# Steps 14 and 15 of a transformer layer interleaved, two late FFN tiles as one sum, and a reordered last step

## The chip, the cores and the metric

The kernel runs on one core of one Trainium2 chip. The metric is the device time of one execution in microseconds (us). A core has five engines with instruction queues of their own, which meet only through semaphores: TensorE (PE, matrix products; its weight loads are shown as PEld), VectorE (DVE), ScalarE (ACT), GpSimd (POOL) and SyncE (SP), which here only issues DMAs. TensorE reads SBUF and writes PSUM.

## The reference

One pre-norm layer on 4 batches of 512 rows of 512 numbers: attention with 16 heads of 32, RMS norm and rotary embedding on q and k, causal mask, residual; then a feed-forward product (FFN) whose input and weight are both rounded to fp8 in blocks of 128, residual. Shortened:

```python
def _layernorm(x, axis=-1, eps=1e-05):
    m = jnp.mean(x, axis=axis, keepdims=True)
    v = jnp.var(x, axis=axis, keepdims=True)
    return (x - m) / jnp.sqrt(v + eps)

def _L0_attn_ref(x, w_qkv, w_out, q_gamma, k_gamma):     # x: 4 x 512 x 512, 16 heads of 32
    q, k, v = jnp.split(jnp.einsum('bnh,hm->bnm', x, w_qkv), 3, axis=-1)   # then split into heads
    q, k = rmsnorm(q, q_gamma), rmsnorm(k, k_gamma)
    q = q * cos + rotate_half(q) * sin                    # and the same for k
    scores = jnp.einsum('bhqd,bhkd->bhqk', q, k) / np.sqrt(HD)
    scores = jnp.where(mask[None, None, :, :], scores, NEG)   # causal
    attn = jax.nn.softmax(scores, axis=-1)
    out = jnp.einsum('bhqk,bhkd->bhqd', attn, v)
    return jnp.einsum('bnh,hm->bnm', out.transpose(0, 2, 1, 3).reshape(b, n, H), w_out)

def _quant_dequant(x_flat):                               # blocks of 128, MAXVAL = 448
    xb = x_flat.reshape(-1, BLOCK)
    s = jnp.max(jnp.abs(xb), axis=1, keepdims=True) / MAXVAL
    q = (xb / s).astype(jnp.float8_e4m3fn)
    return (q.astype(jnp.float32) * s).reshape(x_flat.shape)

x = x + attn(layernorm(x), w_qkv, w_out, q_gamma, k_gamma)
h = layernorm(x)
x = x + quant_dequant(h) @ quant_dequant(weight).T
```

## The kernel before

**Steps.** A batch has four steps, one for each group of four heads (`hg` 0 to 3), so there are 16 steps, `s = 4 * b + hg`. In step s, TensorE computes q, k and v for step s + 2 (`project`), transposes q and k of step s + 1 (`transpose_qk`), and does two kinds of score products for step s. The first kind, `scores`, runs over query tiles in 11 units, and VectorE takes the maximum of each row (`row_max`). After the eleventh unit TensorE transposes the maxima (`transpose_max`), ScalarE negates them (negmax) and a DMA puts them as a row into `q_stack`. The second kind, `t_scores`, computes transposed scores less that maximum in 10 units, ScalarE takes the exponential of each (`exp`), and `attend` multiplies them with v (into bank `pv`) and sums them (into bank `dn`) for the quotient, which VectorE forms in `normalise` with a reciprocal and two transposes.

**Stack.** All products are of full precision by splitting each factor in a high and a low part (`_hi`, `_lo`). For q and k three such parts stand above each other in the partitions of `q_stack` and `k_stack`. They are put there by 24 DMAs a step (`stack`, L327 to L334), 8 for q and 8 for k out of the high part, 4 and 4 out of the low part, all on SyncE's queue, one step ahead. `scores` of a step wait for all 24.

**FFN.** The FFN of batch b - 1 runs inside the steps of batch b. A tile is 128 rows; ScalarE normalises it (`ffn_ln_apply`), VectorE computes the block scales, rescales, and prepares the rounding step (`ffn_quant`), GpSimd rounds (`round_fp8`), TensorE transposes the rounded numbers (`transpose_q8`), multiplies each block of 128 into a bank of its own (`ffn`, 8 products), and VectorE adds the four banks with their scales onto the residual in `x1` (`ffn_sum`, four operations). In the last batch the tiles 0 and 1 of batch 2 are done in step 13 and the tiles 2 and 3 in step 14.

**Last step.** Step 15 has nothing to prepare, and a code of its own. `last_step_scores` does the query-tile scores with the remaining attention of step 14 and the first half of the output projection (`last_out`), `last_step_attend` does the transposed scores tile by tile (`last_scores`, `last_attend`), so that each of the four row tiles can go through the output projection, layer norm, rounding and FFN on its own. There the rounded numbers are multiplied by their scales before the product (ScalarE, `last_scaled`, four operations a tile), transposed (`last_transpose`), split in high and low by ScalarE (`last_x_hi`) and VectorE (`last_x_lo`), multiplied into one bank with 12 products (`last_ffn`) and added once (`last_sum`). The block scales of a tile are `last_block_scales` (three operations on VectorE), its rounding step `last_steps` (two), its mean and variance `last_moments`, its negative mean over deviation `last_shift` behind a power on GpSimd (`last_power`).

**Order.** Each engine runs its instructions strictly in the order in which they are written; a wait holds up everything behind it on that engine. Two banks each (`sp` for query-tile scores, `tp` for transposed scores) let a unit be computed while the one before is read.

## Time and profile before

| | us |
|---|---|
| median of 3 timed runs | 557.92 |
| lowest, highest | 557.68, 558.88 |
| profiled execution, its own time | 556.78 |
| its span | 555.0 |
| busy in the span: PE, DVE, POOL, ACT | 473.1, 395.6, 272.2, 224.8 |

The span runs from the first to the last instruction of the profiled execution; the rest of its time lies around it. Busy time is summed over the span and so mixes stages with different limits. All that is changed lies behind 455.5 us, where step 14 starts. In the rows, L12 is line 12 of the kernel, `out<-in` are tiles, a number in brackets with an arrow is the engine's idle time ahead of the row and what ended it. Matrix products overlap, so their durations are longer than the distance from one to the next.

### The profile page before, as it was taken

The page shows a single profiled execution, that of the slowest core. Times are in us where ns is not written, and L with a number is a line of the kernel's source. Part 1 is how long each engine was busy: PE and PEld are TensorE (multiplying, and loading weights), DVE is VectorE, ACT ScalarE, POOL GpSimd, SP SyncE. Part 2 cuts the span into 40 slices and gives each one's busy share as a digit, 9 for nine tenths or more (in the row PEclk, how much of TensorE's full clock was granted, in tenths as well). Part 3 has the DMA queues.
Part 4 walks back from the last instruction along what each step waited for, and adds up shares of the span by engine and source line. Part 5 has one row for each costly group of instructions (what it writes and reads, how often), then busy time and mean ns, then how long its engine had stood idle before and what let it go on. Part 6 is the DMA issues. An engine that isn't in the chain of part 4 may idle for free.

```text
span 555.0 us, 8955 instructions
## 1 busy us (share of the span) xinstructions
PE 473.1 (85%) x3202; PEld 348.9 (63%) x3202; DVE 395.6 (71%) x1023; ACT 224.8 (41%) x481; POOL 272.2 (49%) x189
## 2 busy tenths in 40 slices
PE   1685677999998999898998999999999886989465
PEld 1684646685866776767585867575867653557344
DVE  5989496766659476889786677878746878665542
ACT  3422145555353525453534444444351351404441
POOL 3067046457392837293918292757555393101340
PEclk9997778999999999999999999999999996999769
DMA  8205142413264031312372221314330313320001
GB/s 297 93 2 154 40 98 89 98 43 92 62 185 118 20 87 29 73 45 68 106 227 57 53 63 39 77 34 122 138 92 1 82 34 77 113 77 2 2 19 57
DMA packets 30252, 43.88 MB, mean 79 GB/s; under 512 B 7296, under 2 KB 10752, under 8 KB 30208
## 3 DMA queue, kind: packets, MB, share of 16 engines
q1 hardware_dynamic: 28112, 40.04, 26.9%
q10 hardware_dynamic: 2096, 3.28, 1.7%
q8 instruction: 25, 0.41, 0.3%
q14 instruction: 19, 0.16, 0.1%
HBM read 13.80 MB, written 4.19 MB: 32 GB/s over the span
## 4 chain that ended last, share of the span: by engine, by line
PE 65%; DVE 22%; ACT 5%; DMA 3%; SPq 2%; issue 2%; POOL 0%; DVEq 0%; ACTq 0%
DVE sp L992 7%; PE gp L436 6%; PE sp L464 6%; PE gp L437 6%; PE gp L438 6%; PE pv L508 6%; PE dn L508 5%; PE tp L488 5%; PE tp L483 4%; SPq L333 2%; PE tp L449 2%; ACT prob L771 2%; DVE qkT_lo L981 2%; DVE ln_st L943 2%; PE gp L382 2%
## 5 line engine op out<-in xcount | busy, mean ns | idle before, releaser
L992 DVE CUSTOM_DVE_ANT_0 sp<-sp,mask_q 128x128 f32<-128x128 f32 (+3 forms) x256 | 121.4, 513 | 55.9 <-PE sp L464 54.0
L771 ACT ACTIVATE prob<-tp 128x512 f32<-128x512 f32 x150 | 82.4, 601 | 75.5 <-PE tp L488 72.5
L436 PE MATMUL gp<-wqkv_hi,hT_hi 128*128 128x384 f32 x256 | 93.0, 363 | 11.5 <-DVE wffn_lo L1090 6.3
L464 PE MATMUL sp<-k_stack,q_stack 96*128 96x128 f32 (+3 forms) x256 | 76.8, 356 | 14.1 <-DVE rowmax L992 8.9
L437 PE MATMUL gp<-wqkv_lo,hT_hi 128*128 128x384 f32 x256 | 88.8, 347 | 0.0
L438 PE MATMUL gp<-wqkv_hi,hT_lo 128*128 128x384 f32 x256 | 88.3, 345 | 0.0
L1289 POOL TENSOR_TENSOR ss<-ss,half_neg 128x32 f32<-128x32 f32 x16 | 87.4, 5463 | 0.6 <-DVE ss L969 0.5
L1299 POOL TENSOR_TENSOR rot<-qk,rope_c 128x512 f32<-128x512 f32 x32 | 40.4, 1282 | 80.6 <-ACT qk L751 79.3
L488 PE MATMUL tp<-q_stack,k_stack 97*128 97x384 f32 (+2 forms) x240 | 69.7, 374 | 0.0
L751 ACT COPY qk<-gp 128x256 f32<-128x256 f32 x64 | 23.9, 374 | 106.3 <-PE gp L438 101.3
L436 PEld LDWEIGHTS gp<-wqkv_hi,hT_hi 128*128 128x128 f32 x256 | 50.4, 197 | 23.7 <-issue 17.4
L464 PEld LDWEIGHTS sp<-k_stack,q_stack 96*128 96x128 f32 x256 | 44.9, 195 | 30.1 <-DVE rowmax L992 22.5
L437 PEld LDWEIGHTS gp<-wqkv_lo,hT_hi 128*128 128x128 f32 x256 | 50.5, 197 | 2.4
L438 PEld LDWEIGHTS gp<-wqkv_hi,hT_lo 128*128 128x128 f32 x256 | 49.8, 195 | 0.0
L483 PE MATMUL tp<-ident_bf,mask_q 128*128 128x256 bf16 (+1 forms) x150 | 40.3, 268 | 10.9 <-ACT prob L771 7.1
L508 PE MATMUL pv<-prob,v 128*32 128x512 f32 (+3 forms) x480 | 42.8, 453 | 1.4 <-DVE att L1011 1.4
L488 PEld LDWEIGHTS tp<-q_stack,k_stack 97*128 97x128 f32 x240 | 42.0, 206 | 0.2
L508 PE MATMUL dn<-prob,ones 128*32 128x512 f32 (+3 forms) x480 | 41.7, 443 | 0.0
L483 PEld LDWEIGHTS tp<-ident_bf,mask_q 128*128 128x128 bf16 x150 | 14.7, 98 | 41.7 <-ACT prob L771 24.6
L315 POOL TENSOR_TENSOR tmp<-qk,rope_s 128x256 f32<-128x256 f32 x56 | 40.3, 753 | 0.0
L1321 POOL TENSOR_TENSOR attT_lo<-att,attT_hi 128x512 fp32r<-128x512 f32 x15 | 19.2, 1279 | 39.3 <-ACT attT_hi L775 39.3
L967 DVE TENSOR_REDUCE ss<-tmp 128x32 f32<-128x1024 f32 x16 | 19.5, 1220 | 24.3 <-ACT tmp L758 24.3
(228 smaller groups left out, 858.4 us busy)
## 6 DMA issues: line engine op xcount, KB each, us to landing
q_stack<-qkT_hi SPq DMA_DIRECT2D x128, 64.0 KB, 2.0
k_stack<-qkT_hi SPq DMA_DIRECT2D x128, 64.0 KB, 2.0
q_stack<-qkT_lo SPq DMA_DIRECT2D x64, 64.0 KB, 2.0
k_stack<-qkT_lo SPq DMA_DIRECT2D x64, 64.0 KB, 2.0
x<-in_L_attn_x SPq DMA_DIRECT2D x4, 1024.0 KB, 5.5
out<-x SPq DMA_DIRECT2D x16, 256.0 KB, 2.1
xh<-in_L_attn_x ACTq DMA_DIRECT2D x3, 1024.0 KB, 6.4
prob<-in_L_attn_w_qkv SPq DMA_DIRECT2D x3, 576.0 KB, 7.1
```

The lines of the kernel that those rows point to most:

```text
L315: eng.tensor_tensor(t4[:, :, i, :, h * HALF:(h + 1) * HALF], src, sin, ALU.mult).then_inc(s_sin, 1)
L436: pe.matmul(dst, a_hi[:, i, :], w_hi[:, i], start=(i == 0), stop=False)
L437: pe.matmul(dst, a_hi[:, i, :], w_lo[:, i], start=False, stop=False)
L438: mm = pe.matmul(dst, a_lo[:, i, :], w_hi[:, i], start=False, stop=(i == G - 1))
L464: mm = pe.matmul(bank[:, lo:lo + width], q_st[:, j, t * P:(t + 1) * P], k_st[:, j, 0:width], start=(i == 0), stop=True, skip_group_check=True)
L483: pe.matmul(bank[:].rearrange("p (a n) -> p a n", n=P)[:, 0:(n - 1) * step + 1:step, :], mask_q[:, N - P:N], ident_bf[:].unsqueeze(1).to_b ...
L488: mm = pe.matmul(bank[:, lo:lo + width], k_st[:, j, kt * P:(kt + 1) * P], q_st[:, j, kt * P:N], start=False, stop=True, skip_group_check=True)
L508: mm = pe.matmul(dst[c, kt * P:N], lhs, prob[:, u, lo:lo + N - kt * P], start=(kt == 0), stop=(last_chunk and n == len(by_kt) - 1), skip_g ...
L771: act.activation(prob[:, v, :], tp[v % 2][:], ACT.Exp, scale=SM_SCALE).then_inc(s_exp, 1)
L992: ins = dve.tensor_tensor_reduce(out=src, in0=src, in1=mask_q[:, N - w:N], scale=1.0, scalar=NEG, op0=ALU.add, op1=ALU.max, accum_out=m[:, ...
L1289: pool.tensor_tensor(dst, src, half_neg[:].to_broadcast([P, src.shape[-1]]), ALU.pow).then_inc(done, 1)
L1299: pool.tensor_tensor(r[:, :, i], raw[:, :, i], cos, ALU.mult).then_inc(s_cos, 1)
```

## The change

It has four parts.

1. The query-tile scores of step 15 move in between the transposed scores of step 14 (`late_steps` on TensorE), so that each engine has work of both steps. What step 15 needs, its transposed q and k and its stack, is therefore prepared at the start of step 14. The stack of step 15 is issued from two queues: SyncE issues the 12 copies of q, ScalarE the 12 of k (`stack_rows`).
2. The tiles 2 and 3 of batch 2's FFN are done as the last step's are: scales multiplied in before the product, 12 products into one bank, one sum. With the four tiles of batch 3 they are numbered w = 0 to 5 (`LATE`). Their sums come within step 15's maxima, so SyncE stores them and loads the last residual later.
3. In the last step ScalarE does all ten exponentials before it normalises the first tile, and TensorE's order there is another.
4. GpSimd, which rounds, also multiplies by the scales (`late_round`, a third operation), which ScalarE did with four.

TensorE in step 14, from the second unit of scores, before: L464 is `scores`, L449 `transpose_qk`, L471 `transpose_max`, L508 `attend` (of step 13), L533 the transposed rounded tile.

```order
L464 MATMUL sp<-k_stack,q_stack 128x256 x4
L449 MATMUL tp<-ident,rot 128x128 x8
L464 MATMUL sp<-k_stack,q_stack 128x384 x4
L464 MATMUL sp<-k_stack,q_stack 128x512 x4
L471 MATMUL sp<-ident,rowmax 16x128
L508 MATMUL pv<-prob,v 32x384 x4
L508 MATMUL pv<-prob,v 32x128 x4
L508 MATMUL dn<-prob,ones 32x384 x4
L508 MATMUL dn<-prob,ones 32x128 x4
L508 MATMUL pv<-prob,v 32x256 x4
L508 MATMUL dn<-prob,ones 32x256 x4
L533 MATMUL gp<-ident_bf,q 128x128 x4
```

TensorE at the same place now, from the middle of `attend` of step 13: L474 is `scores` of step 14, L459 `transpose_qk`, L518 `attend`, L645 the transposed late tile, L394 the first product of the late FFN.

```order
L518 MATMUL dn<-prob,ones 32x128 x4
L459 MATMUL tp<-ident,rot 128x128 x8
L474 MATMUL sp<-k_stack,q_stack 128x256 x2
L518 MATMUL pv<-prob,v 32x256 x4
L518 MATMUL dn<-prob,ones 32x256 x4
L474 MATMUL sp<-k_stack,q_stack 128x256 x2
L474 MATMUL sp<-k_stack,q_stack 128x384 x4
L474 MATMUL sp<-k_stack,q_stack 128x512
L645 MATMUL gp<-ident,xh 128x128 x4
L474 MATMUL sp<-k_stack,q_stack 128x512 x3
L645 MATMUL gp<-ident,xh 128x128 x4
L394 MATMUL gp<-wffn_hi,hT_hi 128x512
```

The attention products of step 13 moved ahead into the scores, and the two late tiles stand between and behind the scores and ahead of the transposed maxima, which come 12 products after the last row.

ScalarE, step 14 before: L786 normalises a tile, L765 is the high part of q and k, L887 negmax, L889 its DMA, L797 the rounded tile's copy, L771 an exponential.

```order
L786 ACTIVATE y<-x,f_nm,f_rs 128x512
L765 CAST qkT_hi<-tp 128x512 x2
L786 ACTIVATE xh<-x,f_nm,f_rs 128x512
L887 ACTIVATE negmax<-sp 16x128
L889 DMA q_stack<-negmax 1x16x128
L797 CAST q8T<-gp 128x512
L771 ACTIVATE prob<-tp 128x512 x4
```

ScalarE, step 14 now: L817 normalises, L858 rescales a tile, L796 is the high part of q and k, L324 are the stack's DMAs, L863 the high part of a late tile, L869 and L871 are negmax and its DMA.

```order
L817 ACTIVATE y<-x,f_nm,f_rs 128x512
L817 ACTIVATE xh<-x,f_nm,f_rs 128x512
L858 ACTIVATE y<-y,ss 128x128 x4
L796 CAST qkT_hi<-tp 128x512 x2
L858 ACTIVATE xh<-xh,ss 128x128 x4
L324 DMA k_stack<-qkT_hi 32x512 x8
L863 CAST hT_hi<-gp 128x512
L324 DMA k_stack<-qkT_lo 32x512 x4
L863 CAST hT_hi<-gp 128x512
L869 ACTIVATE negmax<-sp 16x128
L871 DMA q_stack<-negmax 1x16x128
```

The high part of q and k now stands behind the rescaling of the first late tile, and 12 DMAs and four operations of the FFN stand ahead of negmax.

The diff, cut:

```diff
@@ -45,6 +45,7 @@
+LATE = (2, 3, 0, 1, 2, 3)
...
@@ -314,6 +316,14 @@
+        def stack_rows(eng, s, hg, rows, src, ready):
+
+            eng.wait_ge(ready, 2 * (s + 1))
+            for r, i in rows:
+                for j in range(HG):
+                    eng.dma_start(f((q_stack, k_stack)[i][r * HD:(r + 1) * HD, hg % 2, j, :]),
+                                  f(src[j * HD:(j + 1) * HD, i, :])).then_inc(s_stack, 16)
...
@@ -354,7 +358,10 @@
-                    if not (last and hg == 3):
+                    if last and hg == 2:
+                        stack_rows(q, s + 1, 3, ((0, 0), (1, 0)), qkT_hi, s_qk_hi)
+                        stack_rows(q, s + 1, 3, ((2, 0),), qkT_lo, s_qk_lo)
+                    elif not (last and hg == 3):
                         stack(s + 1, (hg + 1) % G)
...
@@ -363,13 +370,18 @@
                         if not first:
-                            store(b - 1, range(TT))
+                            store(b - 1, range(2) if last else range(TT))
+                        if last:
+                            for w in range(2):
+                                q.wait_ge(s_fin, w + 1)
+                                q.dma_start(out_t[b - 1, LATE[w]], x1[:, LATE[w], :]).then_inc(s_out, 16)
+                        if not first:
                             q.wait_ge(s_out, 16 * TT * b)
...
@@ -608,6 +618,10 @@
+                if groups[0] == 0 and t < 2:
+                    pe.wait_ge(s_fin, t + 1)
+                elif groups[0] == 0 and t == 2:
+                    banks_free(G * B - 1)
...
@@ -623,62 +637,79 @@
 
-            def last_transpose(t):
-                pe.wait_ge(s_z[t], 15)
-                pe.wait_ge(s_x1, TT * (B - 1) + t + 1)
+            def late_transpose(w):
+                pe.wait_ge(s_z[w], 12)
+                if w >= 2:
+                    pe.wait_ge(s_x1, TT * (B - 1) + LATE[w] + 1)
                 for g in range(G):
-                    mm = pe.transpose(block_of(slot[t], g), block_of(last_deq[t], g), ident[:])
+                    mm = pe.transpose(block_of(late_bank[w], g), block_of(late_deq[w], g), ident[:])
...
+            def late_steps(s):
+
+                scores(s, 2, 0)
+                attend(s - 1, 1, range(4, 8), 8, False, False)
+                transpose_qk(s + 1)
+                scores(s, 2, 1)
+                attend(s - 1, 1, range(8, 10), 10, False, True)
+                for u in range(2, 8):
+                    scores(s, 2, u)
+                late_transpose(0)
+                for u in range(8, NS):
+                    scores(s, 2, u)
+                late_transpose(1)
+                late_ffn(0)
+                transpose_max(s, 2)
+                late_ffn(1)
+                pe.wait_ge(s_mneg, s + 1)
+                scores(s + 1, 3, 0)
+                scores(s + 1, 3, 1)
+                for v in range(NST - 1):
+                    t_scores(s, 2, v, True)
+                    if v > 0:
+                        scores(s + 1, 3, v + 1)
+                    if v == 7:
+                        attend(s, 2, range(0, 4), 4, True, False)
+                t_scores(s, 2, NST - 1, True)
+                scores(s + 1, 3, NS - 1)
+                attend(s, 2, range(4, 8), 8, False, False)
+                attend(s, 2, range(8, 10), 10, False, True)
+                transpose_max(s + 1, 3)
+
+            def last_step(s):
+
+                last_out(0, (0, 1))
+                last_out(1, (0, 1))
                 last_scores(s, 0)
                 last_scores(s, 1)
-                last_out(0, (2,))
+                last_out(2, (0, 1))
                 last_scores(s, 2)
                 last_attend(s, 0)
-                last_out(1, (2,))
                 last_scores(s, 3)
+                last_attend(s, 1)
+                last_out(0, (2,))
                 last_scores(s, 4)
-                last_attend(s, 1)
                 last_out(0, (3,))
                 last_scores(s, 5)
                 last_scores(s, 6)
-                last_out(2, (2,))
+                last_out(1, (2, 3))
                 last_attend(s, 2)
-                last_out(1, (3,))
                 last_scores(s, 7)
                 last_scores(s, 8)
-                last_out(3, (2,))
+                last_out(2, (2,))
                 last_scores(s, 9)
                 last_out(2, (3,))
                 last_attend(s, 3)
-                last_out(3, (3,))
-                for t in range(TT):
-                    last_transpose(t)
-                    last_ffn(t)
+                last_out(3, (0, 1, 2, 3))
+                for w in range(2, len(LATE)):
+                    late_transpose(w)
+                    late_ffn(w)
...
@@ -818,54 +849,79 @@
...
+            def late_steps(s):
+
+                ffn_ln_apply(B - 2, 2)
+                ffn_ln_apply(B - 2, 3)
+                late_scaled(0)
+                qk_hi(s + 1)
+                late_scaled(1)
+                stack_rows(act, s + 1, 3, ((2, 1), (0, 1)), qkT_hi, s_qk_hi)
+                late_x_hi(0)
+                stack_rows(act, s + 1, 3, ((1, 1),), qkT_lo, s_qk_lo)
+                late_x_hi(1)
+                shift_row(s, 2)
+                for v in range(NST):
+                    exp(s, v)
+                    if v == 3:
+                        att_hi(s - 1, 1)
+                shift_row(s + 1, 3)
+                att_hi(s, 2)
 
             def last_step(s):
 
-                for v in range(3):
+                for v in range(4):
                     last_exp(s, v)
                 last_att_hi(s, 0)
-                for v in range(3, 5):
+                last_exp(s, 4)
+                last_exp(s, 5)
+                last_att_hi(s, 1)
+                for v in range(6, NST):
                     last_exp(s, v)
-                last_att_hi(s, 1)
-                last_exp(s, 5)
                 last_ln_apply(0)
-                last_exp(s, 6)
-                last_exp(s, 7)
                 last_att_hi(s, 2)
-                last_scaled(last_val[0], last_val[0], 0, last_rscale(0), 3)
-                last_exp(s, 8)
-                last_exp(s, 9)
+                late_scaled(2)
+                last_att_hi(s, 3)
                 last_ln_apply(1)
-                last_att_hi(s, 3)
-                last_scaled(last_val[1], last_val[1], 1, last_rscale(1), 3)
+                late_scaled(3)
                 last_ln_apply(2)
-                last_scaled(last_deq[0], last_val[0], 0, last_scale(0), 11)
-                last_scaled(last_val[2], last_val[2], 2, last_rscale(2), 3)
-                last_x_hi(0)
+                late_x_hi(2)
+                late_scaled(4)
                 last_ln_apply(3)
-                last_scaled(last_deq[1], last_val[1], 1, last_scale(1), 11)
-                last_scaled(last_val[3], last_val[3], 3, last_rscale(3), 3)
-                last_x_hi(1)
-                last_scaled(last_deq[2], last_val[2], 2, last_scale(2), 11)
-                last_x_hi(2)
-                last_scaled(last_deq[3], last_val[3], 3, last_scale(3), 11)
-                last_x_hi(3)
+                late_x_hi(3)
+                late_scaled(5)
+                late_x_hi(4)
+                late_x_hi(5)
 
             def body(b, first, last):
                 for hg in range(G):
                     s = 4 * b + hg
                     more2 = not (last and hg >= 2)
+                    if last and hg == 2:
+                        late_steps(s)
+                        last_step(s + 1)
+                        return
...
@@ -1224,30 +1273,59 @@
...
+            row_max(s - 1, 2, 0)
+            dve.wait_ge(s_rope, s + 1)
+            late_block_scales(0)
+            row_max(s - 1, 2, 1)
+            late_steps(0)
+            row_max(s - 1, 2, 2)
+            late_block_scales(1)
+            row_max(s - 1, 2, 3)
+            qk_lo(s)
+            row_max(s - 1, 2, 4)
+            late_steps(1)
+            for u in range(5, 9):
+                row_max(s - 1, 2, u)
+            late_x_lo(0)
+            row_max(s - 1, 2, 9)
+            row_max(s - 1, 2, 10)
+            late_x_lo(1)
+            for k in range(4):
+                normalise(s - 2, k)
+            late_sum(0)
+            for u in range(3):
+                row_max(s, 3, u)
+            late_sum(1)
+            for u in range(3, NS):
+                row_max(s, 3, u)
+            for k in range(4):
+                normalise(s - 1, k)
 
...
@@ -1376,20 +1456,28 @@
...
+            def late_round(w):
+                pool.wait_ge(s_z[w], 9)
+                pool.tensor_tensor(late_val[w], late_val[w], late_step[w], ALU.add).then_inc(s_z[w], 1)
+                pool.wait_ge(s_z[w], 10)
+                pool.tensor_tensor(late_val[w], late_val[w], late_step[w], ALU.subtract).then_inc(s_z[w], 1)
+                pool.wait_ge(s_z[w], 11)
+                pool.tensor_tensor(late_deq[w].rearrange("p (g n) -> p g n", g=G),
+                                   late_val[w].rearrange("p (g n) -> p g n", g=G),
+                                   late_scale(w).unsqueeze(2).to_broadcast([P, G, P]), ALU.mult).then_inc(s_z[w], 1)
+
+            late_round(0)
+            late_round(1)
+            att_lo(G * B - 3, 1)
+            att_lo(G * B - 2, 2)
             last_power(0)
             last_power(1)
-            last_round(0)
+            late_round(2)
```

## Rows read from the trace of the kernel before

**Rows 1.** Stretches: length, then busy us of PE, PEld, DVE, ACT, POOL; granted clock.

```profile
455.50:468.20 12.70, 7.09 (x28) 3.75 (x24) 11.82 (x44) 2.79 (x5) 5.19 (x4) 0.74 0.26 62
...
473.00:484.00 11.00, 10.59 (x66) 6.24 (x64) 8.28 (x12) 6.42 (x13) 0.00 (x0) 1.00 0.34 107
484.00:495.50 11.50, 9.28 (x80) 5.93 (x76) 7.72 (x33) 0.39 (x1) 1.27 (x1) 1.00 0.32 115
...
531.20:536.60 5.40, 5.35 (x13) 4.09 (x14) 0.94 (x3) 2.11 (x7) 2.04 (x2) 0.50 0.00 0
536.60:552.50 15.90, 10.71 (x49) 7.92 (x47) 5.48 (x9) 4.11 (x11) 2.56 (x2) 1.00 0.13 49
```

**Rows 2.** Timeline of SyncE's queue: start, duration, operation; q and k rows of step 15.

```profile
459.62 4.94 SPq L333 DMA_DIRECT2D q_stack<-qkT_hi  x8
...
473.14 2.49 SPq L333 DMA_DIRECT2D k_stack<-qkT_lo  x4
```

**Rows 3.** Timeline of TensorE, steps 14 and 15.

```profile
468.20 0.38 PE L471 MATMUL sp<-ident,rowmax 128*16 128x128 f32 x1 [1.39 <-DVE rowmax L992]
...
486.57 1.07 PE L508 MATMUL pv<-prob,v 128*32 128x384 f32 x16
```

**Rows 4.** Timeline of VectorE, steps 14 and 15.

```profile
461.67 1.28 DVE L981 TENSOR_TENSOR qkT_lo<-tp,qkT_hi 128x512 fp32r<-128x512 f32 x2
...
465.82 0.99 DVE L1021 TENSOR_SCALAR scl<-amax 128x4 f32<-128x4 f32 x1
```

**Rows 5.** Timeline of GpSimd, from step 14 to the end.

```profile
465.52 1.26 POOL L1317 TENSOR_TENSOR q<-y,mag 128x512 bf16<-128x512 f32 x1
...
515.73 1.27 POOL L1381 TENSOR_TENSOR y<-y,mag 128x512 f32<-128x512 f32 x1 [2.69 <-DVE mag L1241]
517.08 1.27 POOL L1383 TENSOR_TENSOR y<-y,mag 128x512 f32<-128x512 f32 x1
```

**Rows 6.** Timeline of ScalarE, from step 14 to the end.

```profile
458.52 1.07 ACT L765 CAST qkT_hi<-tp 128x512 fp32r<-128x512 f32 x2 [2.02 <-PE tp L449]
...
509.14 0.81 ACT L821 ACTIVATE y<-x,f_nm,f_rs 128x512 f32<-128x512 f32 x1 [1.83 <-DVE f_nm L1224]
...
523.24 1.28 ACT L827 ACTIVATE xh<-xh,ss 128x128 f32<-128x128 f32 x4 [2.71 <-DVE ss L1234]
...
547.37 0.59 ACT L831 CAST hT_hi<-sp 128x512 fp32r<-128x512 f32 x1 [3.14 <-PE sp L630]
```

**Rows 7.** The tile negmax: from issue of its DMA to landing, least, median and most.

```profile
DMA to landing us min/median/max: 1.8/2.0/4.0
```

**Rows 8.** Timeline of TensorE, last step.

```profile
499.10 0.39 PE L586 MATMUL tp<-ident_bf,mask_q 128*128 128x512 bf16 x1
...
515.74 1.49 PE L605 MATMUL dn<-prob,v 128*32 128x128 f32 x32 [1.13 <-ACT prob L813]
...
531.25 0.80 PE L382 MATMUL gp<-wffn_hi,hT_hi 128*128 128x512 f32 x1 [3.70 <-DVE hT_lo L1245]
```

**Rows 9.** Timeline of VectorE, last step.

```profile
506.40 0.68 DVE L1066 TENSOR_TENSOR x<-gp,x 128x512 f32<-128x512 f32 x1
...
508.12 0.15 DVE L1220 TENSOR_SCALAR f_var<-f_mv 128x1 f32<-128x1 f32 x1
...
512.32 0.68 DVE L1229 TENSOR_REDUCE ss<-y 128x4 f32<-128x512 f32 x1
...
513.24 0.18 DVE L1234 RECIPROCAL ss<-scl 128x4 f32<-128x4 f32 x1
...
519.00 0.32 DVE L1200 STREAM_TRANSPOSE att<-dn 128x128 f32<-128x128 f32 x1 [3.35 <-PE dn L605]
...
519.91 0.29 DVE L1206 TENSOR_TENSOR att<-dn,att 128x128 f32<-128x128 f32 x1
...
525.01 0.43 DVE L1241 TENSOR_SCALAR xh<-xh 128x512 f32<-128x512 f32 x1
...
551.83 0.69 DVE L1250 TENSOR_TENSOR x<-sp,x 128x512 f32<-128x512 f32 x1 [3.15 <-PE sp L384]
```

198 lines of the change are left out of this document (88 added, 110 removed).

## The prediction

> **What bounds the kernel now.** I read the stretches first [rows 1]. TensorE is busy for 10.6 of the 11.0 us from 473 to 484, for 9.3 of the 11.5 us from 484 to 495.5, for 7.1 of the 12.7 us from 455.5 to 468.2, and there the granted clock averages 0.74 of full speed. So the last batch's steps 14 and 15 hold two kinds of time: a stretch in which VectorE's row maxima are busy for 11.8 of 12.7 us and TensorE waits, and stretches in which TensorE is the bound. After 531.2 come four FFN products in series: the first takes 5.35 us at clock 0.50, the other three fill 15.9 us at clock 1.00. Second the queue of SyncE [rows 2]: the 24 row copies of step 15 run from 459.62 to 475.63, 8 of them in 4.94, so 0.62 each. Third the timelines around the change [rows 3 to 9]. Three times matter: the row maxima of step 14 are transposed at 468.20 [rows 3], the transposed scores of the last step start at 499.10, the first FFN product of the tail at 531.25 [rows 8], and the last sum starts at 551.83 [rows 9]. I call 499.10 L; from it to the end of the last sum (552.52) it is 53.4 us, and 2.5 us of store follow in the span of 555.0.
>
> **Stage A, up to the transposed maxima of step 14: later by 6.5 us.** VectorE now has, among the row maxima, two tiles' block scales and rounding steps. Block scales take 1.10 (512.32 to 513.42), steps 0.9 (two operations as the one at 525.01, 0.43) [rows 9]. The rescaling of these two tiles goes from VectorE to ScalarE (1.28 for four pieces) [rows 6]. Tile 2: the scales end at 458.5, ScalarE rescales until 459.8, and only then come the casts of the transposed q and k (1.07, 458.52 before) [rows 6]; they end at 460.8, 1.2 later than before. VectorE: steps of tile 2 until 461.0, one maximum, block scales of tile 3 until 462.85, one maximum, the low parts of q and k (1.2) [rows 4] until 464.65, one maximum, steps of tile 3 until 466.05. GpSimd rounds and multiplies by the scales: three operations 1.35 apart [rows 5], 4.05 a tile; the third is not in the trace, and I take 1.27, that of the two others of its size. Its bounds are 0 and twice that. So tile 2 is ready at 465.1, tile 3 at 470.1.
> ScalarE after rescaling tile 3 (464.2) issues 8 copies of k, then the cast of tile 2, 4 copies, the cast of tile 3. A copy on its queue is not in the trace; SyncE's 0.62 [rows 2] is the value. Bounds: none of its time, and 1.2, if two queues halve each other. At 0.62 the cast of tile 2 is at 469.2 to 469.8, VectorE's low part is done at 470.45, and TensorE, which must first transpose tile 3 (ready 470.1), starts the FFN product of tile 2 at 470.8. The two paths end together: with free issues nothing is won; at 1.2 each it starts 3 us later. The clock is low here, as before [rows 1]; 12 products take 5.3 at the low clock and half at the high one, and with the change of clock in the middle I take 3.9. The maxima of step 14 are transposed at 474.7 instead of 468.20 [rows 3].
>
> **Stage B, steps 14 and 15 interleaved: 12 us shorter** (474.7 to 493.7, against 468.20 to 499.10). From 474.7: transposed maxima 0.3, FFN product of tile 3 2.8 (this hides negmax and its DMA, 2.0 to landing, 4.0 at most [rows 7]), until 477.8. The copies for step 15 must have landed: SyncE's 12 end at 468.2, ScalarE's at 472.2, so they have, with 3 us to spare. Then one block with the transposed scores of step 14, the scores of step 15 and the attention products of 14. Its TensorE time comes from rows 1: 10.59 + 9.28 = 19.9, less the two FFN tiles in it (8 products and 4 transposes, 2.25 each) and 12 output products (2.8), leaves 12.6. VectorE's maxima for it are at most 7.7 [rows 1] with two late operations of 0.7, ScalarE was busy for 6.4 with the same ten exponentials and three more operations, so TensorE bounds it, and I add 0.5 for waits: 490.9. Then 12 output products, 2.8, under which negmax travels (0.3 and 2.0): the last scores start at 493.7. All of VectorE's normalisation, which starts at 495.36 in the trace [rows 4], starts at 490.7 and is hidden too.
>
> **A price against it.** A VectorE scale of 4 elements took 0.99 and ended at 466.81, where another fits in the 0.24 between a reduction's end (513.00) and 513.24; GpSimd's operation beside the long one ran from 465.52 to 466.78 [rows 4, 5, 9]. GpSimd's rounding of tile 2 has its second operation start 1.43 after the steps end, and VectorE's scale for tile 3 comes 1.39 after them: it either slips in or waits 1.25, and all of stage A behind it. I take half, 0.6. In the last step the same meeting holds a shift back by 0.5. The Trainium skill (SBUF — State Buffer, Who interferes with whom) says that the two engines share one pair of ports, which whoever issues first holds for the whole instruction; by that rule the wait would be one whole GpSimd operation or nothing, and the trace agrees with 0.99.
> With 0.6 for this and 0.2 for small latencies L is 494.5, 4.6 earlier than 499.10.
>
> **The two queues.** With one queue the 24 issues would start at 460.8 and end at 476.8, landed at 478.8, 1 us after the scores want them (477.8). So the split is worth 1 us here and not the 7.5 us of issue that it moves. The Trainium skill (DMA: Bandwidth & Descriptors, Issuing engines are not separate DMA queues) says that more issuing engines save only the time of initiating, usually small beside the transfer. By that the split would be worth nothing; here the initiating is the longer part (0.62 each against 2.0 to landing once), and no run shows two busy queues yet.
>
> **Stage C, the last step: nothing.** Relative to L. Exponentials first: walking the order with each wait, the tenth ends at 14.6 (the trace has the products behind it at 515.74, 16.6 after L [rows 8]). Behind it on ScalarE: normalised tile 0 (0.81 [rows 6]) until 15.3, then a cast. VectorE: block scales until 16.45, sum and moments of tile 1 (506.40 to 508.27, 1.87 [rows 9]) until 18.3, low part of tile 2 until 18.55. TensorE's last product of output tile 2 waits for that, and the attention products of tile 3 stand behind it: 19.4, against 16.6 before. This is what the order gives away. They take 3.2, as from 515.74 until VectorE takes over at 519.00 [rows 8, 9], until 22.6. Normalisation of tile 3 1.2 (519.00 to 520.20), cast 0.3, normalised tile 1 0.8: 24.95; block scales 26.05, low part 26.3, moments of tile 2 28.1, steps, power and shift 1.4 with the port: 29.5; normalised tile 2 0.8, the cast 0.55 [rows 6], low part 0.7 with gaps: the first FFN product at 31.5, against 32.15 before. It takes 5.3: 36.8. Before, the other three took 5.1 each (536.6 to 551.83). Now VectorE has steps of tile 3 (0.9) ahead of the low part of tile 2, 0.5 late, and GpSimd's three operations behind them 0.5 more: 3 times 5.1 plus 1.0, and 0.7 for the sum, 53.7 after L. The second rescaling on ScalarE (4 times 1.28) that goes lay under FFN products and other tiles' work: nothing.
>
> **Sum.** 494.5 + 53.7 = 548.2, and 2.5 make 550.7 against 555.0: 4.3 less, so 552.5 for this execution's 556.78. It lies 0.2% under the median of the timed ones, 557.92; from the median this gives 553.6.
>
> **Rivals.**
> 1. Tail clock. If TensorE falls to the low level in the last three products, each costs 2.5 more: 553.6 + 7.5 = 561.1, slower. Against: the gaps between them are 2.3 now and 2.4 to 2.8 then, and the stretch was at 1.00 [rows 1]; for: at 455.5 to 468.2 7.1 busy of 12.7 was idle enough. It decides from two products on. 7%.
> 2. Two queues slow each other, 1.2 an issue: FFN product of tile 2 3 us later, 556.6. For: negmax landed in up to 4.0 [rows 7], beside SyncE's copies. 12%.
> 3. The interleaved block does not reach TensorE's sum, since each pair of banks waits as it did from 484 to 495.5 (2.2 idle in 11.5 [rows 1]) twice over: +3, 556.6. 12%.
> 4. The last step keeps the high clock at the first FFN product, since more output products stand close before it: 2.5 less, 551.1. For: the gap ahead of it shrinks from 3.7 [rows 8] to 3.2. 14%.
> Forecast, within 1.5 us: 55%.
>
> **Numbers.** 0.2% is 1.1 us, about what a measurement tells from no change. Rivals 2 and 3 straddle it: same gets a third of their 24%, 0.09. Slower is rival 1 with the two of them together, 0.08. Range: 550.8 (rival 4) to 557.0 (above 2 and 3), which leaves out rival 1 and small tails.
>
> **What would show it.** Transposed maxima of step 14 near 475 and the FFN product of tile 2 before them; VectorE's scale for tile 3 at 0.17 or 1.2; 12 copies on ScalarE's queue at 0.6; the block of steps 14 and 15 in 13 us with TensorE over 90% busy; L near 494.5; attention products of tile 3 at L + 19.4; the first FFN product at L + 31.5. It is wrong if L is not earlier, or if the tail after L is longer than 55.

## The result, and the profile after

The changed kernel takes 553.13 us (median of 4 runs, 552.40 to 555.31). Beside it the kernel before took 558.21 (4 runs, 557.68 to 558.88); the ratio is 0.992, with a 95% interval of 0.9893 to 0.9948. A second group of 6 runs gave 553.71 and a ratio of 0.993 (0.9907 to 0.9953). The forecast was 553.6. The medians lie 5.1 us apart in the first group and 3.4 in the second, and the intervals reach to within half a per cent of no change, so the size rests on the two groups together, and where the time went rests on the traces.

The profiled execution of the changed kernel is its slowest, 555.31 us with a span of 553.5. The code ahead of step 14 is the same in both kernels, and yet the first scores of step 14 start at 457.94 in it and at 455.57 before. Over all the profiled executions below that start lies between 455.6 and 457.9. So I compare by stretches of the last two steps: S is the first scores of step 14, T14 and T15 the transposed row maxima of the two steps, B the first scores of step 15, E the end of the last sum. Times are in us.

| kernel | S to T14 | T14 to B | B to T15 | T15 to E | S to E |
|---|---|---|---|---|---|
| before | 12.63 | | | 56.96 | 96.95 |
| changed, first profile | 18.91 | 2.91 | 12.58 | 58.71 | 93.11 |
| changed, second profile | 18.68 | 2.91 | 12.57 | 58.71 | 92.87 |

T14 to T15 was 27.36 before and is 15.5 now. The last two steps are 3.8 to 4.1 us shorter, by 6.0 to 6.3 lost up to T14, 11.9 won from there to T15, and 1.75 lost after it. L, the start of the last transposed scores, is T15 + 3.54 before and T15 + 2.90 now; so S to L went from 43.5 to 37.3 and 37.1, and L to E from 53.4 to 55.8. Twelve output products that stood among the scores of step 15 before now stand behind T15, where there are 24 in place of 12; TensorE takes 2.8 us for twelve, and this belongs to what is won ahead of T15 and lost behind it.

The changed kernel by stretches (length, then busy us of PE, PEld, DVE, ACT, POOL; granted clock; DMA share; GB/s). They answer [rows 1].

```profile
457.94:476.85 18.91, 14.27 (x96) 9.69 (x93) 15.82 (x50) 6.31 (x15) 10.29 (x8) 0.82 0.43 112
476.85:479.76 2.91, 2.91 (x15) 2.37 (x13) 0.94 (x2) 0.27 (x1) 0.00 (x0) 1.00 0.25 93
479.76:492.34 12.58, 12.00 (x107) 6.79 (x106) 8.25 (x33) 6.25 (x11) 1.28 (x1) 1.00 0.32 106
...
495.24:509.70 14.46, 13.98 (x162) 11.44 (x161) 5.65 (x20) 5.98 (x12) 1.83 (x2) 1.00 0.01 2
509.70:523.09 13.39, 7.52 (x77) 5.43 (x77) 6.11 (x21) 3.97 (x10) 4.13 (x4) 0.75 0.01 1
523.09:533.15 10.06, 6.60 (x19) 5.02 (x20) 6.78 (x20) 4.35 (x11) 5.03 (x6) 0.66 0.00 0
533.15:545.70 12.55, 7.82 (x37) 5.63 (x36) 6.64 (x11) 3.04 (x7) 7.05 (x6) 1.00 0.16 62
545.70:551.05 5.35, 4.62 (x12) 3.18 (x12) 0.69 (x1) 0.00 (x0) 0.00 (x0) 0.68 0.01 3
```

The third row is the interleaved block: TensorE is busy for 12.00 of 12.58 us where it was for 9.3 of 11.5. The fifth is what TensorE has to wait for in the last step, 7.5 busy of 13.4. The last is the last FFN product, and its clock is 0.68: in the kernel before the stretch of the last three was at 1.00 [rows 1].

Its queues during step 14, which answer [rows 2] (SyncE's, then ScalarE's; ScalarE's first two of 8 copies, which stand among its activations, are left out):

```profile
463.68 5.17 SPq L324 DMA_DIRECT2D q_stack<-qkT_hi  x8
468.90 2.53 SPq L324 DMA_DIRECT2D q_stack<-qkT_lo  x4
```

```profile
466.66 3.83 ACTq L324 DMA_DIRECT2D k_stack<-qkT_hi  x6
470.57 0.59 ACT L863 CAST hT_hi<-gp 128x512 fp32r<-128x512 f32 x1 [3.89 <-PE gp L645]
470.58 2.49 ACTq L324 DMA_DIRECT2D k_stack<-qkT_lo  x4
```

Twelve copies on each, 0.65 each on SyncE (5.17 for 8) and 0.64 on ScalarE (3.83 for 6) while both run. ScalarE's cast of late tile 2 starts at 470.57, 0.01 us ahead of its next four copies: the queue issues while the activation runs.

TensorE of the changed kernel, the points the prediction named, answering [rows 3, 8]:

```profile
471.81 0.80 PE L474 MATMUL sp<-k_stack,q_stack 96*128 96x512 f32 x1 [0.42 <-DVE rowmax L1039]
472.41 1.05 PE L645 MATMUL gp<-ident,xh 128*128 128x128 f32 x4
473.11 0.78 PE L394 MATMUL gp<-wffn_hi,hT_hi 128*128 128x512 f32 x1
...
476.85 0.27 PE L481 MATMUL sp<-ident,rowmax 128*16 128x128 f32 x1
...
479.76 0.84 PE L474 MATMUL sp<-k_stack,q_stack 96*128 96x128 f32 x6
...
492.34 0.28 PE L481 MATMUL sp<-ident,rowmax 128*16 128x128 f32 x1
...
514.18 0.80 PE L631 MATMUL sp<-wout_hi,attT_hi 128*128 128x512 f32 x1 [4.49 <-DVE attT_lo L1259]
...
515.76 1.94 PE L615 MATMUL dn<-prob,v 128*32 128x128 f32 x32
...
527.95 0.80 PE L394 MATMUL gp<-wffn_hi,hT_hi 128*128 128x512 f32 x1 [3.46 <-DVE hT_lo L1295]
...
540.40 0.50 PE L394 MATMUL sp<-wffn_hi,hT_hi 128*128 128x512 f32 x1 [1.74 <-DVE hT_lo L1295]
...
545.70 0.51 PE L394 MATMUL sp<-wffn_hi,hT_hi 128*128 128x512 f32 x1 [1.40 <-DVE hT_lo L1295]
...
546.78 0.63 PE L395 MATMUL sp<-wffn_lo,hT_hi 128*128 128x512 f32 x1
```

And the three other engines at the two places that the tail turns on (ScalarE, VectorE, GpSimd), answering [rows 5, 6, 9]:

```profile
510.22 0.80 ACT L852 ACTIVATE y<-x,f_nm,f_rs 128x512 f32<-128x512 f32 x1
510.93 0.28 ACT L848 CAST attT_hi<-att 128x128 fp32r<-128x128 f32 x1
```

```profile
513.85 0.28 DVE L1259 TENSOR_TENSOR attT_lo<-att,attT_hi 128x128 fp32r<-128x128 f32 x1
...
535.72 1.05 DVE L1282 TENSOR_SCALAR scl<-ss 128x4 f32<-128x4 f32 x1
```

```profile
535.71 1.04 POOL L1465 TENSOR_TENSOR xh<-tmp,scl 128x512 f32<-128x512 f32 x1
```

The output product at 514.18 waits 4.49 us for VectorE's low part of attention tile 2. That part starts at 513.85, 2.6 us after its input, the cast of 510.93, was there: it stands behind a tile's scales and another tile's moments. The three output products from 514.18 on take 1.6 us, at the low clock, and the attention products behind them (515.76) come at L + 20.5 and run at it too, 3.6 us with the sums. The last FFN product (545.70) starts at the high clock behind a wait of 1.40 and falls to the low one from its fourth instruction on, while the product before it (540.40), behind a wait of 1.74, keeps the high one. GpSimd's third operation takes 1.04 (the two others 1.27), and beside it a VectorE operation on four elements takes 1.05.

### The profile page after: what moved, and what is told of

It reads as the page before. It is cut to its first block, busy times and chain, and to the rows that moved or that the text cites. A ratio compares the mean times of both kernels' runs of the same rounds, so it can differ in the third digit from the quotient of the medians.

```text
span 553.5 us, 8953 instructions
## 1 busy us (share of the span) xinstructions
PE 477.4 (86%) x3210; PEld 353.5 (64%) x3210; DVE 392.5 (71%) x1017; ACT 223.2 (40%) x473; POOL 278.7 (50%) x195
## 4 chain that ended last, share of the span: by engine, by line
PE 60%; DVE 18%; SPq 5%; POOL 4%; ACT 4%; issue 4%; DMA 3%; POOLq 0%; DVEq 0%; ACTq 0%
PE gp L446 6%; PE sp L474 6%; PE gp L447 5%; PE gp L448 5%; SPq L324 5%; DVE sp L1039 5%; PE pv L518 5%; PE tp L498 5%; PE dn L518 4%; PE tp L493 3%; PE tp L459 2%; PE gp L394 2%; PE gp L395 2%; PE gp L396 2%; ACT prob L802 2%
## 5 line engine op out<-in xcount | busy, mean ns | idle before, releaser
L474 PE MATMUL sp<-k_stack,q_stack 96*128 96x128 f32 (+3 forms) x256 | 77.3, 356 | 14.5 <-DVE rowmax L1039 9.0
L474 PEld LDWEIGHTS sp<-k_stack,q_stack 96*128 96x128 f32 x256 | 45.2, 195 | 29.2 <-DVE rowmax L1039 22.1
L493 PE MATMUL tp<-ident_bf,mask_q 128*128 128x256 bf16 (+1 forms) x150 | 40.5, 270 | 10.8 <-ACT prob L802 6.8
L518 PE MATMUL pv<-prob,v 128*32 128x512 f32 (+3 forms) x480 | 42.7, 451 | 0.5 <-DVE att L1058 0.4
L518 PE MATMUL dn<-prob,ones 128*32 128x512 f32 (+3 forms) x480 | 41.8, 443 | 0.0
L1399 POOL TENSOR_TENSOR attT_lo<-att,attT_hi 128x512 fp32r<-128x512 f32 x15 | 19.2, 1282 | 36.9 <-ACT attT_hi L806 36.9
```

The source lines that it names most:

```text
L474: mm = pe.matmul(bank[:, lo:lo + width], q_st[:, j, t * P:(t + 1) * P], k_st[:, j, 0:width], start=(i == 0), stop=True, skip_group_check=True)
L493: pe.matmul(bank[:].rearrange("p (a n) -> p a n", n=P)[:, 0:(n - 1) * step + 1:step, :], mask_q[:, N - P:N], ident_bf[:].unsqueeze(1).to_b ...
L518: mm = pe.matmul(dst[c, kt * P:N], lhs, prob[:, u, lo:lo + N - kt * P], start=(kt == 0), stop=(last_chunk and n == len(by_kt) - 1), skip_g ...
```

## The experiments

Twelve runs of ten kernels; e6 and e7 ran twice. The stretches are those of the table above and are read against the second profile of the changed kernel, S to E 92.87. Runs of one group stood side by side on one chip: e1 to e4; a1, e5, e8 and e6; e7 and e6 again; e9 and e7 again.

| kernel | S to T14 | B to T15 | T15 to E | S to E | median us | ratio to before, 95% |
|---|---|---|---|---|---|---|
| a1 changed again | 18.68 | 12.57 | 58.71 | 92.87 | 553.71 | 0.993 (0.9907 to 0.9953) |
| e1 one queue | 19.01 | 12.66 | 57.25 | 91.94 | 553.76 | 0.9932 (0.9907 to 0.9956) |
| e2 serial | 19.96 | 18.82 | 57.82 | 99.52 | 562.01 | 1.0087 (1.0059 to 1.0114) |
| e3 old order in the last step | 19.11 | 12.59 | 57.76 | 92.36 | 554.10 | 0.9934 (0.9912 to 0.9956) |
| e4 clock held | 19.97 | 12.58 | 53.81 | 89.28 | 550.91 | 0.9872 (0.9848 to 0.9895) |
| e5 scales on ScalarE | 18.76 | 12.59 | 58.92 | 93.18 | 553.73 | 0.9923 (0.9896 to 0.9949) |
| e8 tile 2 early | 18.69 | 12.58 | 55.48 | 89.66 | 550.75 | 0.988 (0.9846 to 0.9915) |
| e6 new order | 18.66 | 12.59 | 44.49 | 78.65 | 540.48 | 0.9691 (0.9657 to 0.9725) |
| e6 again | 18.93 | 12.58 | 44.48 | 78.90 | 539.64 | 0.9687 (0.9657 to 0.9718) |
| e7 another order, pipelined | 18.77 | 12.57 | 43.64 | 77.89 | 539.08 | 0.9678 (0.9647 to 0.971) |
| e7 again | 19.29 | 12.58 | 43.62 | 78.39 | 539.02 | 0.9695 (0.9665 to 0.9725) |
| e9 clock held in step 14 too | 18.81 | 12.57 | 43.65 | 77.95 | 538.52 | 0.9674 (0.965 to 0.9699) |

**a1, the changed kernel again.**

> The changed kernel once more, unchanged, beside the kernels of this group, so that they have it on the same chip. Expected: ratio to before 0.992; first scores of step 14 to last transposed scores 37.3 us; from there to the end of the last sum 55.8 us, or 54.3 where the last FFN product keeps the high clock, as it did with one queue for the stack.

The ratio is 0.993. S to L is 37.1 and L to E 55.8 in this profile too, and the last FFN product is at the low clock again. So what the first profile showed is not a chance of one execution, but the last product can go the other way, as e1 shows, whose last step has the same instructions.

**e1, is the second queue worth anything?** Step 14's copies for step 15, all on SyncE:

```diff
-                    if last and hg == 2:
-                        stack_rows(q, s + 1, 3, ((0, 0), (1, 0)), qkT_hi, s_qk_hi)
-                        stack_rows(q, s + 1, 3, ((2, 0),), qkT_lo, s_qk_lo)
-                    elif not (last and hg == 3):
+                    if not (last and hg == 3):
                         stack(s + 1, (hg + 1) % G)
...
-                stack_rows(act, s + 1, 3, ((2, 1), (0, 1)), qkT_hi, s_qk_hi)
-                stack_rows(act, s + 1, 3, ((1, 1),), qkT_lo, s_qk_lo)
```

> The changed kernel with all 24 copies of the stack of step 15 in SyncE's queue again, the rest as changed. In the changed kernel SyncE's 12 end 13.5 us after the first scores of step 14 and the first scores of step 15 run 21.8 us after them. Mine: 12 more issues of 0.62 us end at 21.0, the last lands 2.0 later at 23.0 to 23.1, so the scores of step 15 start at about +23.1 instead of +21.8: 1.3 us slower at every later point, ratio to the changed kernel 1.002. Rival A (issue time and queues do not matter): scores of step 15 stay at +21.8, 0 us. Rival B (the two queues are worth their whole 7.5 us): about +7 us.

SyncE's last four copies and TensorE's first scores of step 15 with one queue:

```profile
475.18 2.49 SPq L324 DMA_DIRECT2D k_stack<-qkT_lo  x4
```

```profile
479.48 0.92 PE L471 MATMUL sp<-k_stack,q_stack 96*128 96x128 f32 x6
...
545.59 0.51 PE L391 MATMUL sp<-wffn_hi,hT_hi 128*128 128x512 f32 x1 [1.40 <-DVE hT_lo L1290]
...
548.26 0.40 PE L393 MATMUL sp<-wffn_hi,hT_lo 128*128 128x512 f32 x1
```

The last copy is issued by 477.67, S + 20.2, and the scores start at 479.48, 3.02 us after T14 in place of 2.91; the block behind takes 12.66 in place of 12.57. The second queue is worth 0.1 to 0.2 us. I had 1.0 in the prediction and 1.3 here. The casts that the copies wait for came 0.6 earlier after S than in the first profile of the changed kernel, and the queue alone takes 0.62 a copy, not 0.65; so the last issue is 0.8 us earlier than I worked out, and its landing falls just where the scores want to start. The Trainium skill (DMA: Bandwidth & Descriptors, Issuing engines are not separate DMA queues) says that issuing from several engines saves only the time of initiating, usually small beside the transfer; by that the split is worth nothing, and the measured time stands nearer to that than to my figure. But the issuing did become 7.5 us longer on its queue (it ends at S + 12.7 in the second profile of the changed kernel and at S + 20.2 here), and the kernel does not feel it because the FFN products of two tiles lie in front of B.
The rows of the last product are as telling. The order in the last step is that of a1, but the last FFN product (545.59 to 548.3) keeps the high clock, and T15 to E is 57.25, not 58.71. So 1.46 us of the tail is whether that one product falls.

**e2, does the interleaving carry the gain?**

```diff
-                for v in range(NST - 1):
+                for v in range(NST):
                     t_scores(s, 2, v, True)
-                    if v > 0:
-                        scores(s + 1, 3, v + 1)
...
-                t_scores(s, 2, NST - 1, True)
-                scores(s + 1, 3, NS - 1)
+                for u in range(2, NS):
+                    scores(s + 1, 3, u)
```

> The changed kernel with the interleaving alone undone: all ten transposed scores of step 14 (and its attention product of the first four) stand ahead of the scores of step 15 from the third on. Mine (the interleaving carries the gain): the block from the first scores of step 15 to the transposed maxima of step 15 takes 12.6 us in the changed kernel and 15.7 here, since the row maxima on VectorE (seven or eight of about 0.8 us after the last exponential) have nothing beside them: +3.1 us in all. Rival (the gain comes from the late tiles and their sum, the engines catch up anyway): 0 to +0.5 us.

It carries all of it: B to T15 is 18.82 against 12.57, and the kernel is slower than before, 1.0087. (S to T14 is 1.3 longer too, ahead of the edit: the product of late tile 2 runs at the low clock almost to its end there, as it does in e4.) Both numbers that I had were too low. TensorE at the end of the serial block:

```profile
492.43 1.31 PE L474 MATMUL sp<-k_stack,q_stack 96*128 96x512 f32 x2 [0.20 <-DVE rowmax L1037]
494.07 1.44 PE L474 MATMUL sp<-k_stack,q_stack 96*128 96x512 f32 x2 [0.33 <-DVE rowmax L1037]
495.44 1.94 PE L518 MATMUL pv<-prob,v 128*32 128x384 f32 x16
```

With no transposed scores beside them the scores wait for VectorE one by one, and the clock is low behind those waits: two scores of 512 columns take 1.44 and sixteen attention products take 1.94 where the same sixteen took 1.07 [rows 3]. My 3.1 counted the row maxima and not this.

**e3, the order of the last step alone.** TensorE's, ScalarE's and VectorE's calls as before the change, GpSimd still with three operations a tile. The ScalarE part of the edit, as a sample:

```diff
-                for v in range(4):
+                for v in range(3):
                     last_exp(s, v)
                 last_att_hi(s, 0)
...
-                for v in range(6, NST):
-                    last_exp(s, v)
+                last_exp(s, 5)
                 last_ln_apply(0)
+                last_exp(s, 6)
+                last_exp(s, 7)
```

> The changed kernel with the last step's order of before on TensorE, ScalarE and VectorE (exponentials mixed with the normalisations of the FFN again), GpSimd still with its third operation for each tile. L is the start of the last transposed scores. My prediction's claim (the order of the last step gives and takes nothing): 0, within 0.5 us, the last sum at L+55.8. Rival, from the trace of the changed kernel, where the first normalisation stands 4.5 us behind its input because the exponentials are ahead of it: the attention products of tile 3 back from L+20.5 to about L+17, the first late FFN product from L+32.7 to about L+31, 1 to 2 us faster in all.

Counted from L, the attention products of tile 3 are back at L + 16.6 and the first FFN product starts at L + 31.7, the places that the rival gave them. But L itself moved: this order has all 24 output products ahead of L, T15 to L is 5.70 and not 2.90, so only times from T15 can be compared with a1. Counted so, the first FFN product is not earlier:

```profile
528.61 0.80 PE L394 MATMUL gp<-wffn_hi,hT_hi 128*128 128x512 f32 x1 [6.64 <-DVE hT_lo L1299]
```

It starts at T15 + 37.4, against T15 + 35.6 in a1 and T15 + 35.7 before the change. The later ones then follow more closely, and the last keeps the high clock. T15 to E is 57.76: 0.95 less than a1, at the lower edge of the rival's 1 to 2, but 0.5 more than e1, whose last product keeps the clock too. So where the last product runs at the same clock, the two orders are worth the same within half a microsecond, as predicted; whether the old order is also what kept the clock there is not shown. Against before (56.96, last product at the high clock) it is 0.8 longer, and that is the sum of two: T15 to L is 2.16 longer, with twelve output products more in it, and L to E is 1.37 shorter (52.06 against 53.43), with a first FFN product of 4.6 in place of 5.5 us.

**e5, the scales on ScalarE again.**

```diff
+            def late_rescaled(w):
+                act.wait_ge(s_z[w], 11)
+                for g in range(G):
+                    act.activation(block_of(late_deq[w], g), block_of(late_val[w], g), ACT.Copy,
+                                   scale=late_scale(w)[:, g:g + 1]).then_inc(s_z[w], 1)
...
+                if w >= 2:
+                    return
                 pool.wait_ge(s_z[w], 11)
                 pool.tensor_tensor(late_deq[w]...
```

> The changed kernel with the last rounding step of the four late tiles of the last batch (the product with the scales) on ScalarE again, four activations a tile, as before the change; GpSimd keeps it for the two tiles of the batch before. Theory 1 (moving it is worth little): GpSimd's operation takes 1.04 us, ScalarE's four 1.28, so 0.2 us a tile and only the last tile's counts, and VectorE's scale of the last tile is no longer held up (1.05 us against 0.17 in the changed kernel): within 0.5 us. Rival (ScalarE is what the change relieved): its casts of the transposed tiles come 1 us later behind the scales, +1 us a tile that binds, 2 to 4 us slower.

```profile
542.65 0.66 PE L645 MATMUL sp<-ident,xh 128*128 128x128 f32 x4 [0.38 <-ACT xh L864]
```

```profile
534.55 0.17 DVE L1292 TENSOR_SCALAR scl<-ss 128x4 f32<-128x4 f32 x1
```

T15 to E is 58.92 against 58.71: the last transposes wait 0.38 for ScalarE where they waited 0.18 for GpSimd, which is my 0.2. And VectorE's operation on four elements, 1.03 in a1 and 1.05 in the first profile, takes 0.17 once GpSimd's third operation is gone from beside it. That is the port wait of the prediction, taken away at its cause. The Trainium skill (SBUF — State Buffer, Who interferes with whom) says that where a VectorE instruction takes the pair of ports that it shares with GpSimd, whichever of the two issues first has them for its whole instruction, and e5 agrees with it. The wait is then the rest of GpSimd's operation, and not all of it or nothing, as I wrote in the prediction: at other places the same operation of VectorE took 0.51 and 0.58. It costs nothing here: in the first profile VectorE waits 1.27 us for TensorE just after it.

**e4, is it the waits that drop the clock?** Products that nothing reads, in TensorE's waits (I call them fillers):

```diff
+            def hold(n):
+
+                for _ in range(n):
+                    pe.matmul(tp[0][:].rearrange("p (j n) -> p j n", n=P), mask_q[:, N - P:N],
+                              ident_bf[:].unsqueeze(1).to_broadcast([P, HG, P]), start=True, stop=True, ...)
...
                 last_scores(s, 9)
+                pe.wait_ge(s_exp, NST * s + 9)
+                hold(18)
                 last_out(2, (3,))
                 last_attend(s, 3)
-                last_out(3, (0, 1, 2, 3))
+                last_out(3, (0, 1, 2))
+                hold(5)
+                last_out(3, (3,))
                 for w in range(2, len(LATE)):
                     late_transpose(w)
+                    hold(14 if w == 2 else 5)
                     late_ffn(w)
```

> The changed kernel with products of the mask by the identity (128x512 bf16, into a PSUM bank that is read no more; they add work and change nothing that is computed) in TensorE's waits of the last step: 18 ahead of the last output product of tile 2, 5 ahead of that of tile 3, 14 ahead of the first FFN product and 5 ahead of each later one. At L+14.5 to L+55.8 the changed kernel has three stretches at the low clock: attention products of tile 3 (3.6 us, 1.9 at the high one), first FFN product (5.2 against 2.9), last FFN product (4.45 against 2.9). Theory (the clock falls because TensorE waits, and each wait filled keeps it): those three at 1.9, 2.9 and 2.9, the last sum at about L+50.5, 4.5 to 5.7 us faster. Rival A (the low clock in these stretches is hidden, another engine sets the steps): 1 us or less. Rival B (filled waits make the clock fall elsewhere, or the products delay the real ones): 0 or slower.

```profile
508.26 4.06 PE L688 MATMUL tp<-ident_bf,mask_q 128*128 128x512 bf16 x18
...
513.81 1.08 PE L615 MATMUL dn<-prob,v 128*32 128x128 f32 x32
...
524.32 0.50 PE L394 MATMUL gp<-wffn_hi,hT_hi 128*128 128x512 f32 x1 [0.44 <-DVE hT_lo L1307]
...
530.55 0.50 PE L394 MATMUL gp<-wffn_hi,hT_hi 128*128 128x512 f32 x1 [1.65 <-DVE hT_lo L1307]
```

The wait for VectorE at the last output product of tile 2 ends at the same point, T15 + 21.8, but the attention products after it take 1.9 and not 3.6. The first FFN product runs 3.1 and not 5.4, the last 3.1 and not 4.6. Those three sum to 5.5, and the tail is 4.9 shorter (E at L + 50.9). In order: the first FFN product starts 2.4 earlier than in a1, the second 3.3 earlier and not 4.7, and the last ends 4.9 earlier. What is lost between the first and the second is found in the wait of the second, 1.65 behind its five fillers (530.55), for VectorE. So the low clock is a consequence of the waits. The times say the same: 0.9872 against 0.9932 for e1 and 0.9934 for e3, in the same group, and the intervals of e4 and these two do not overlap.

**e8, is the 4.5 us wait a dependence?** Three calls moved:

```diff
-                last_ln_apply(0)
                 last_att_hi(s, 2)
+                last_ln_apply(0)
...
             last_normalise(2)
+            last_att_lo(2)
             late_block_scales(2)
             last_moments(1)
-            last_att_lo(2)
+            last_normalise(3)
             late_steps(2)
             last_shift(1)
-            last_normalise(3)
```

> The changed kernel with three calls moved: on ScalarE the cast of the attention of tile 2 ahead of the first normalisation; on VectorE its low part ahead of the scales of the first late tile, and the attention of tile 3 normalised ahead of the rounding steps of that tile. Theory (TensorE's wait of 4.5 us in the last step, which drops its clock, is an order of two queues and no dependence): the wait is 1.2 us, the last output product of tile 2 at L+15.5 instead of L+18.9, the attention products of tile 3 at the high clock and at L+16.3 instead of L+20.5, first FFN product at about L+29 (and not at the low clock throughout), 2 to 4 us faster in all. Rival (the path to the first FFN product goes through another engine, VectorE or GpSimd): those points move, the first FFN product stays at L+32.7, 0 us.

```profile
509.75 0.50 PE L631 MATMUL sp<-wout_hi,attT_hi 128*128 128x512 f32 x1 [1.20 <-DVE attT_lo L1268]
...
510.64 1.08 PE L615 MATMUL dn<-prob,v 128*32 128x128 f32 x32
...
518.90 0.79 PE L631 MATMUL sp<-wout_hi,attT_hi 128*128 128x512 f32 x1 [4.00 <-DVE attT_lo L1268]
...
523.76 0.80 PE L394 MATMUL gp<-wffn_hi,hT_hi 128*128 128x512 f32 x1 [2.36 <-DVE hT_lo L1304]
```

The wait is 1.20, the product comes at L + 15.65 and the attention products at L + 16.5 at the high clock: all as expected. The first FFN product moves from L + 32.7 to L + 29.7 (I had 29), though still at the low clock, and E by 3.2. It was an order of queues. The next wait takes its place at once: 4.00 at 518.90, for the low part of tile 3, behind which the clock is low again.

**e6, how much is order?** The same instructions in the last step, in an order that I got by letting each queue choose, from the durations in the changed kernel's trace, what the longest remaining path asks for. ScalarE's and VectorE's lists (x_lo, x_hi: the two parts of a transposed late tile):

```
ScalarE: exp 0-2, att_hi 0, exp 3 4, att_hi 1, exp 5, ln_apply 0, exp 6, att_hi 2, scaled 0,
         exp 7-9, ln_apply 1, scaled 1, x_hi 0, att_hi 3, ln_apply 2, scaled 2, x_hi 1,
         ln_apply 3, scaled 3, x_hi 2, x_hi 3
VectorE: normalise 0, att_lo 0, normalise 1, moments 0, att_lo 1, shift 0, normalise 2, scales 0,
         att_lo 2, moments 1, steps 0, shift 1, moments 2, scales 1, normalise 3, steps 1, shift 2,
         att_lo 3, x_lo 0, scales 2, moments 3, steps 2, shift 3, x_lo 1, scales 3, sum 0,
         steps 3, sum 1, x_lo 2, sum 2, x_lo 3, sum 3
```

TensorE's output products of tiles 0 to 3 are taken one group at a time where their inputs come, and the transposes of the first late tile stand among those of tile 3.

> The changed kernel with the last step's calls in another order on TensorE, ScalarE and VectorE, made from the durations in the changed kernel's trace: exponentials and normalisations of the FFN mixed, so that the first late tile is rounded 6 us earlier, its transposes in the middle of the output products of tile 3, tile 0 first through everything. GpSimd's list is the same. Theory (what bounds the last step is the order of four queues; nothing in it is at its limit, TensorE has 27 us of work in the 36 after its last transposed scores): first FFN product at L+21, no wait over 1.5 us before it, the last sum at L+39 to L+43, 12 to 16 us faster. Rival A (queues wait for one another at other places in practice, and the clock falls in the new gaps of 1.4 us): 3 to 8 us faster. Rival B (a port shared by VectorE and GpSimd stretches both): each GpSimd tile takes 1 us more, 8 to 11 us faster.

Stretches of this kernel, columns as above:

```profile
494.49:511.08 16.59, 15.55 (x169) 12.35 (x168) 10.31 (x34) 9.07 (x20) 3.59 (x4) 1.00 0.01 2
511.08:520.41 9.33, 7.79 (x90) 5.92 (x90) 8.64 (x25) 4.77 (x12) 6.92 (x8) 1.00 0.01 2
520.41:536.08 15.67, 10.68 (x49) 7.87 (x47) 7.48 (x15) 3.75 (x8) 7.77 (x7) 1.00 0.13 50
```

ScalarE's first normalisation and TensorE's first FFN product:

```profile
504.98 0.81 ACT L863 ACTIVATE y<-x,f_nm,f_rs 128x512 f32<-128x512 f32 x1 [1.82 <-DVE f_nm L1288]
```

```profile
517.60 0.40 PE L394 MATMUL gp<-wffn_hi,hT_hi 128*128 128x512 f32 x1
```

540.48 us in place of 553.71, ratio 0.9691, where both stood in one group; a second group gave 539.64 and 0.9687 (0.9657 to 0.9718):

> e6_new_order once more, beside the pipelined kernel on the same chip. Expected: ratio to before 0.969, the last sum at L+41.6.

The tail is 44.49 from T15 in the one and 44.48 in the other. E is at L + 41.6, the first FFN product at L + 23.1, and the granted clock is 1.00 from L to the end: TensorE's longest wait is 1.54 us. The first normalisation starts at L + 10.5; in the changed kernel at L + 15.0, behind the four last exponentials. From T15 to E 14.2 us are gone. From L to E TensorE is busy for 34.0 us, against 40.5 in the changed kernel with the same products (13.98, 7.52, 6.60, 7.82 and 4.62 in its stretches): 6.5 are the low clock, and 7.7 are idle time that is gone. My 12 to 16 held, though the first FFN product was to come at L + 21; the port (rival B) shows once, where VectorE's operation on four elements takes 0.58.

**e7, the FFN products pipelined, and once more another order.** The part of the edit in the FFN products, against e6:

```diff
-                late_ffn(2)
+                late_ffn(2, 0)
+                late_ffn(2, 1)
                 late_transpose(3)
-                late_ffn(3)
+                hold(10)
+                late_ffn(3, 0)
                 late_transpose(4)
-                late_ffn(4)
+                late_ffn(3, 1)
+                hold(5)
+                late_ffn(4, 0)
                 late_transpose(5)
-                late_ffn(5)
+                late_ffn(4, 1)
+                hold(4)
+                late_ffn(5, 0)
+                late_ffn(5, 1)
```

> The order of e6_new_order carried on into the late FFN products: each in two halves, with the transposes of the next tile between them, and 10, 5 and 4 products into the unused PSUM bank (mask by identity, no part of the result) in the waits ahead of the later ones to hold the clock. In e6_new_order the four products each follow their own transposes with a wait of 1.40 to 1.47 us for ScalarE's cast and VectorE's low part, and the last sum ends at L+41.6. Theory (the wait behind each transpose can be covered by the product before): three waits shorter by 1.4, less what VectorE's chain of the last tile takes back (its steps come at L+28 by the same durations): end at L+39 to L+40, 1.5 to 2.5 us faster than e6_new_order. Rival (VectorE or GpSimd already sets the pace of the late tiles): 0 to 0.5.

TensorE ahead of the second late product, and VectorE at the same place:

```profile
518.60 2.32 PE L696 MATMUL tp<-ident_bf,mask_q 128*128 128x512 bf16 x10
522.38 0.50 PE L653 MATMUL gp<-wffn_hi,hT_hi 128*128 128x512 f32 x1 [1.46 <-DVE hT_lo L1332]
```

```profile
520.63 0.90 DVE L1319 TENSOR_SCALAR scl<-ss 128x4 f32<-128x4 f32 x1
...
521.66 0.66 DVE L1332 TENSOR_TENSOR hT_lo<-gp,hT_hi 128x512 fp32r<-128x512 f32 x1
```

0.85 us from T15 to E, less than the 1.5 to 2.5 that I expected and more than the rival's 0.5. And the 0.85 cannot be put down to the pipelining: this kernel also has the last step in another order than e6 on TensorE, ScalarE and VectorE (the expectation takes it for e6's order carried on, which it is not), and its first FFN product starts at L + 21.3 in place of L + 23.1. The second starts 0.6 later than in e6 (L + 28.5 and 27.9), the fourth 0.9 earlier (36.9 and 37.8). The waits ahead of the third and fourth product are gone. But the second now waits longer than it did (10 fillers, 2.3 us, and 1.46 more), because VectorE's low part for it starts only at 521.66, behind the first sum and the scales of the last tile, one of them 0.90 long for four elements beside a GpSimd operation; in e6 it stood ahead of both. That is again an order, so whether VectorE's work itself limits the pace there, as the rival has it, is not shown. What each of the two edits is worth alone was not tried. The medians, 539.08 and 539.64 in one group, don't tell the two kernels apart. A second group:

> e7_pipelined once more beside it, on the same chip. Expected: first scores of step 14 to its transposed maxima 18.8 us, ratio to before 0.968.

539.02, ratio 0.9695 (0.9665 to 0.9725), T15 to E 43.62: the same. S to T14 is 19.29 and not 18.8. A GpSimd operation of step 13 ends at S + 2.1 in place of S + 1.5 and VectorE's scales of late tile 2 wait for it, and then 0.3 more beside the next one (0.51 for four elements); the product of late tile 2 starts 0.34 later after S, and takes 4.0 and not 3.8.

**e9, the clock in step 14.**

```diff
                 for u in range(2, 8):
+                    if u == 5:
+                        pe.wait_ge(s_qk_lo, 2 * (s + 2))
+                    if u >= 5:
+                        hold(4 if u < 7 else 3)
                     scores(s, 2, u)
```

> e7_pipelined with 11 more products into an unused PSUM bank (mask by identity, no part of the result) in TensorE's waits during the row maxima of step 14: 4, 4 and 3 ahead of the scores that wait 1.03, 1.23 and 0.84 us for VectorE. There the granted clock falls, and the first products of late tile 2 (four to five of 12) run at 0.43 us each in place of 0.23; in the profile of e4_hold_clock all 12 did and the time from the first scores of step 14 to its transposed maxima was 20.0 us against 18.7. Theory (the waits lower the clock): all 12 at 0.23, that time 17.8, about 0.9 us less than in e7_pipelined. Rival (the products delay the scores and the row maxima behind them): 18.7 to 19.5, no gain or up to 0.8 slower.

```profile
466.11 1.04 PE L665 MATMUL tp<-ident_bf,mask_q 128*128 128x512 bf16 x4 [2.17 <-DVE qkT_lo L1069]
...
467.17 1.68 PE L665 MATMUL tp<-ident_bf,mask_q 128*128 128x512 bf16 x4
...
473.14 0.48 PE L653 MATMUL gp<-wffn_hi,hT_hi 128*128 128x512 f32 x1
```

Half of each came out. All 12 products of late tile 2 run at the high clock (from 473.14, 2.9 us in all, against 3.8 in e7), so the theory on the clock holds here too. But the first fillers had to wait for the bank (2.17 us, for VectorE's low part of q and k), the fillers behind them ran at the low clock (four in 1.68), and the product starts at S + 15.9 and not S + 14.9. S to T14 is 18.81, against 18.77 in the first profile of e7 and 19.29 in the second, which stood beside it; the second started its product 0.34 late for reasons that lie ahead of the fillers and that e9 does not have, so what is left of a gain is 0.2 at most, and not 0.9. The fillers here cost what the clock gave back. Medians of 538.52 and 539.02 in one group, with ratios 0.9674 and 0.9695 whose intervals overlap, are no difference that I can claim.

## Why the prediction was right, and where not

- **The sum.** Forecast 4.3 less, from 4.6 won up to L and 0.3 lost behind it. Measured in the profiles: 6.2 to 6.5 won, 2.4 lost, 3.8 to 4.1 less. The total came out by luck, by two parts that missed by about 2 us in opposite directions. The prediction names as a sign of being wrong that "the tail after L is longer than 55". It is 55.8 in both profiles, so by this sign the stage behind L was wrong.
- **Stage A** (forecast S to T14 19.1, and 0.8 for port and latencies, 19.9): 18.9 and 18.7, and 20.0 in e2 and e4, in which 11 of the 12 products of late tile 2 ran at the low clock. TensorE must transpose tile 3 before the product of tile 2, as described, and starts the product at S + 15.2 and S + 14.9 (forecast 15.2). But the last wait of that path was another. GpSimd is done with tile 3 0.3 us before it is transposed (472.10 and 472.41 in the first profile); what TensorE waits for just ahead is VectorE's row maxima (0.42 at 471.81), and this is so in every profile but e9's. And VectorE's 11.8 busy of 12.7 us [rows 1], from which the prediction starts, are 8.1 of row maxima and 3.8 of FFN and of q and k. The port wait of VectorE's scale for tile 3, half a chance of 1.25, did not occur in any of the thirteen profiles (0.17 in all); the same operation for tile 2, which I had not priced, took 0.50 to 0.51 in four of them and 0.20 to 0.38 in five, beside GpSimd's low part of the attention. The third GpSimd operation takes 1.04, not 1.27. The product of tile 2 over a change of clock (3.9) was 3.7 in both, and 3.7 to 4.1 in the others in which it changed.
- **Stage B.** The block was forecast at 13.1, from 12.6 of TensorE's own time and 0.5 for waits; it took 12.57 to 12.66 in every kernel that has it. TensorE was busy for 12.00, 0.6 less than I had worked out of the rows, and waited for 0.58, as I had it. So the sum of the rows was high by 5%, and why is open. e2 shows that the interleaving is what makes TensorE reach it. Rival 3 did not occur.
- **S to L** is 37.3 and 37.1 in place of 38.9. Of these 1.7, 0.6 is the port wait, 0.2 the latencies, 0.2 to 0.4 the rest of stage A, and 0.6 stage B.
- **The two queues.** The split was forecast at 1 us and is worth 0.1 to 0.2. Both queues were in the sum, so this did not move the total. Rival 2 (an issue of 1.2 when both run) did not occur: 0.65 and 0.64.
- **Stage C, "nothing".** The attention products of tile 3 were forecast at L + 19.4 and found at L + 20.5, the first FFN product at L + 31.5 and L + 32.7, the end at L + 53.7 and L + 55.8. The failed step is the clock behind TensorE's waits. VectorE's queue between the first normalisation and the low part of tile 2 was right (forecast 3.25, measured 3.1). But the ten exponentials ended 0.4 later than forecast, of which 0.3 is left at that low part; the three output products behind the wait of 4.5 took 1.6 and not 0.85, and the attention products until VectorE takes over 3.7 and not 3.2, both at the low clock, where the wait before them had been 1.1; and the last FFN product fell, for 1.46. These 3.0 are set off by 0.9 that I had priced too dear, about half of it ahead of the first FFN product and half behind.

  For the last product I had only a rival of 7%, "It decides from two products on"; one fell in the first profile, a1, e2, e5 and e8, and not in e1, which all have one order of TensorE. That is one of rival 1's three products, at 1.46 and not 2.5. The gaps that the rival set against it as 2.3 are 2.4, 2.0 and 2.0 in the trace of the kernel before, with the transposes in them, and the one ahead of the product that falls is 2.4 too. Rival 4 (the first FFN product keeps the clock) did not occur.
- **What I priced right for the wrong reason.** I called the exponentials first a cost of 2.8 at the attention products that later waits absorb. It is absorbed; e3 shows the two orders equal to 0.5 where the last product runs at one clock. But both orders carry 13 to 14 us of waits and low clock that e6 removes with the same instructions. I had read the tail as "four FFN products in series", where TensorE has 34.0 us of work at the high clock (the PE column of e6's three stretches) in 55.8.

## What to carry to other kernels

Interleave two steps when each is bound by another engine, and price the block by the sum of the busier engine's own time and its waits: here that gave 13.1 us for a block that took 12.6. In a tail with four queues in fixed order, list for each long wait what stood ahead of the releasing instruction in its queue; the wait of 4.5 whose input was there 2.6 us earlier was an order and no dependence, and the order of the last step cost more here (14 us) than the whole change gained (4 us). And count a long wait of TensorE twice: once itself, once for the low clock of the products behind it, which the waits of 3.5 to 6.6 us brought here in every profile.

## What was new about the hardware

- Behind a wait of TensorE of 4.5 us the attention products ran at 1.2 GHz instead of 2.4 and took 3.6 us, and filling the wait with products that nothing reads brought them back to 1.9 (e4); with three stretches so kept the last step is 4.9 us shorter. Waits of 1.4 in e6 left the clock at 1.00; what decides for one product after a wait of 1.4 (low in a1, high in e1, with the same instructions in the last step) stays open. The length of a single wait does not decide it alone: the output product of 522.25 in the kernel before ran at the high clock behind a wait of 3.30, the same one in e3 at the low clock behind 3.33.
- GpSimd's product of 128x512 with a scale broadcast along the row takes 1.04 us, its sum and difference of the same size 1.27.
- Two queues that both issue copies at once take 0.64 to 0.65 a copy, one alone 0.62.
- A VectorE operation on four elements that takes 0.17 alone took up to 1.05 beside a GpSimd operation, and 0.17 again when that operation was taken away (e5).
- The code ahead of step 14 takes up to 2.3 us more or less from one execution to another with the same instructions. Nothing in the runs says why.
